# Attention: the reciprocals of the softmax sums in two pieces or in eight

**Profile.** The page is one execution under the profiler, slowest core; times in us unless marked ns, Lnnn a source line. Parts: engine busy times, 40 slices in busy tenths (PEclk is TensorE's granted clock), DMA queues, the critical chain, the costliest instruction groups (busy, mean ns, idle before and its releaser), DMA issues. The chain is left out here.

```text
span 1154.3 us, 22163 instructions
## 1 busy us (share of the span) xinstructions
PE 1064.9 (92%) x8566; PEld 582.3 (50%) x8566; DVE 1002.0 (87%) x1469; ACT 808.4 (70%) x1654; POOL 244.3 (21%) x345
## 2 busy tenths in 40 slices
PE   5997799999999999999999998997899998799995
PEld 4885233333333333333333333334667766688984
DVE  7776999999999999999999999943499998569887
ACT  4452288888888888888888887873568687343443
POOL 6423300000000000000000000102254333665643
PEclk9898599999999999999999999998899998899997
DMA  8595304414422440442244040211134325634321
GB/s 271 152 316 192 56 13 75 67 25 63 67 48 41 75 65 24 65 67 48 41 75 67 26 68 20 84 53 38 63 111 141 116 79 162 195 85 134 102 74 55
DMA packets 87332, 101.55 MB, mean 88 GB/s; under 512 B 21884, under 2 KB 57212, under 8 KB 87228
## 3 DMA queue, kind: packets, MB, share of 16 engines
q1 hardware_dynamic: 86396, 98.56, 35.8%
q10 hardware_dynamic: 832, 1.58, 0.4%
HBM read 55.09 MB, written 43.88 MB: 86 GB/s over the span
## 5 line engine op out<-in xcount | busy, mean ns | idle before, releaser
L663 ACT ACTIVATE prob<-ps_s 128x512 f32<-128x512 f32 x1024 | 555.8, 597 | 124.5 <-PE ps_s L758 107.6
L684 DVE TENSOR_REDUCE maxes<-ps_m 128x2 f32<-128x1024 f32 x512 | 606.7, 1217 | 18.1 <-PE ps_m L747 14.7
L770 PE MATMUL ps_o<-prob,v_ones 128*32 128x256 f32 x4096 | 327.9, 392 | 7.7 <-issue 7.3
L758 PE MATMUL ps_s<-q_stack,k_stack 64*128 64x512 f32 x1024 | 260.5, 499 | 0.0
L747 PE MATMUL ps_m<-k_stack,q_stack 62*128 62x512 f32 x1024 | 219.4, 422 | 17.9 <-DVE maxes L684 14.2
L758 PEld LDWEIGHTS ps_s<-q_stack,k_stack 64*128 64x128 f32 x1024 | 99.0, 184 | 211.3 <-ACT prob L663 187.6
L770 PEld LDWEIGHTS ps_o<-prob,v_ones 128*32 128x32 f32 x4096 | 81.7, 108 | 192.1 <-issue 102.7
L622 POOL COPY v_ones<-v_all 128x512 f32<-128x512 f32 x16 | 9.8, 614 | 530.1 <-PE ps_o L770 530.1
L747 PEld LDWEIGHTS ps_m<-k_stack,q_stack 62*128 62x128 f32 x1024 | 101.1, 192 | 35.2 <-DVE maxes L684 27.8
L405 ACT ACTIVATE p_parts<-ps_qk,cols 128x512 fp32r<-128x512 f32 x32 | 22.0, 687 | 39.2 <-PE ps_qk L450 33.2
L1385 PE MATMUL p_p<-p_hT,w_p 128*128 128x512 f32 x96 | 44.4, 613 | 2.6 <-ACT p_hT L1150 2.6
(11 more groups left out here) (301 smaller groups left out, 1534.7 us busy)
## 6 DMA issues: line engine op xcount, KB each, us to landing
qk_parts<-p_parts SPq DMA_DIRECT2D x32, 512.0 KB, 7.4
q_stack<-qk_parts SPq DMA_DIRECT2D x96, 128.0 KB, 4.7
k_stack<-qk_parts SPq DMA_DIRECT2D x96, 128.0 KB, 7.7
oT<-o_sb SPq DMA_DIRECT2D x32, 256.0 KB, 4.1
x_all<-in_x_dram SPq DMA_DIRECT2D x8, 512.0 KB, 9.9
heads<-oT SPq DMA_DIRECT2D x16, 256.0 KB
inverse<-inverse_sums SPq DMA_DIRECT2D x16, 256.0 KB
out_dram<-x_all SPq DMA_DIRECT2D x7, 512.0 KB, 3.7
```

The costliest lines, as they stand in the source:

```text
L663: act.activation(prob[at % P_RING][:, h], ps_s[:, (GH * at + h) % S_RING], ACT.Exp, scale=HD ** -0.5).then_inc(exp_done, 1)
L684: dve.tensor_reduce(maxes[:, i // 2, i % 2], ps_m[:, i % M_PAIRS], AX.X, ALU.max).then_inc(m_taken, 1)
L758: pe.matmul(ps_s[:, (GH * (UNITS * slot + KT * qc + kt) + h) % S_RING], r32(k_st[slot][rows, pair, kt * P:(kt + 1) * P]), r32(q_st[slot][r ...
L770: ins = pe.matmul(ps_o[32 * h:32 * h + 32, queries], v_st[slot][:, kt, h], prob[(UNITS * slot + KT * qc + kt) % P_RING][:, h, queries], st ...
```

**Starting point.**

| | before |
|---|---|
| median of 3 runs | 1157.17 us (1152.81 to 1157.96) |
| profiled execution, its time | 1156.36 us |
| profiled execution, its span | 1154.3 us |
| TensorE busy with matmuls | 1064.9 us (92%) |
| VectorE busy | 1002.0 us (87%) |
| ScalarE busy | 808.4 us (70%) |
| mean granted clock of TensorE | 0.962 |
| reduction of ps_m (512 of them) | 606.7 us, 1217 ns each |
| the two reciprocals, 96x256 each | 1705 and 1707 ns |

**Computes.**

```python
B, T, C = 4, 1024, 256; NUM_HEADS = 16; HEAD_DIM = 16
qkv = (h @ w_qkv + b_qkv).reshape(B, T, 3, NUM_HEADS, HEAD_DIM)
q, k, v = ...
scores = jnp.einsum('bhqd,bhkd->bhqk', q, k) / np.sqrt(HEAD_DIM)
attn = jax.nn.softmax(scores, axis=-1)
out = jnp.einsum('bhqk,bhkd->bhqd', attn, v)
out = out @ w_out + b_out
```

**Change tried.** The function that inverts a part of the sums now takes one of eight column slices of 64 and is called within the loop of the reductions of group 14, behind reductions 1, 5, 9 and 13 of each half; before, it took one of two slices of 256 and was called behind each half's transpose. SyncE waits for eight pieces.

```diff
                 if inverses:
-                    sp.wait_ge(inverted, 2)
+                    sp.wait_ge(inverted, 8)
                     sp.dma_start(inverses_of(inverse, early, per_head), sums[:]).then_inc(inverse_out, 16)
...
+            def invert(part):
+
+                dve.wait_ge(sums_in, 16)
+                at = slice(part * CHUNK // 8, (part + 1) * CHUNK // 8)
+                dve.reciprocal(sums[:, at], sums[:, at]).then_inc(inverted, 1)
+
             def maxima(g, qc):
                 half = QC * g + qc
                 steps.at(3 * half)
                 for i in range(M_MMS // 2):
                     dve.wait_ge(m_ready, M_MMS // 2 * half + i + 1)
                     dve.tensor_reduce(maxes[:, i // 2, i % 2], ps_m[:, i % M_PAIRS], AX.X, ALU.max).then_inc(m_taken, 1)
+                    if g == NG - 2 and i % 4 == 1:
+                        invert(4 * qc + i // 4)
...
-            def invert(k):
-                dve.wait_ge(sums_in, 16)
-                at = slice(k * CHUNK // 2, (k + 1) * CHUNK // 2)
-                dve.reciprocal(sums[:, at], sums[:, at]).then_inc(inverted, 1)
-
             for it in range(1, 5):
                 for u in range(3):
                     for qc in range(QC):
                         maxima(3 * it + u, qc)
-                        if 3 * it + u == NG - 2:
-                            invert(qc)
```

**Forecast.** TensorE was taken to set the pace, with VectorE nearly level. Waits of -0.1 to +0.3 us and -1.0 us on average for the clock led to a forecast of 1156.0 us, range 1152.5 to 1159.0 us.

**Outcome.** New time over old: 0.9954, so close to no change.

| | before | after |
|---|---|---|
| median of 20 runs each, taken together | 1157.35 us (1152.81 to 1162.35) | 1151.45 us (1149.78 to 1157.79) |
| ratio | | 0.9954, 95% interval 0.9941 to 0.9967 |
| profiled execution, its time | 1156.36 us | 1152.62 us |
| profiled execution, its span | 1154.3 us | 1150.5 us |
| mean granted clock of TensorE | 0.962 | 0.963 |

The kernel became faster by 0.46% (0.33% to 0.59%), which is 5.3 us of 1157.35 (3.8 to 6.8); the two medians lie 5.9 us apart. In a second comparison, beside the last experiment, the ratio was 0.9950 (0.9934 to 0.9967).

The account below looks back on a forecast made before the run.

Parts of the forecast that it names:

- VectorE has only 0.3 us to spare in a half: Stretch of the change: TensorE sets the pace; VectorE idles once per half, 0.31 us, so about 0.3 us is spare.
- the waits are spread and not removed, 2.8 to 3.2 us either way: TensorE's waits for the maxima, 2.9 us together before, return as smaller ones totalling 2.8 to 3.2 us: -0.1 to +0.3 us.
- the small waits that were forecast: TensorE waiting 0.1 to 0.3 us behind most of the eight pieces.
- the 0.6 us behind the closing steps: A longer wait of TensorE, about 0.6 us, behind the closing steps of each half.
- 0.03 us of overhead on each piece: Estimated overhead on each 0.43 us piece on VectorE; the eight take about 3.6 us against 3.4.
- the buffer doesn't absorb a reciprocal behind the closing steps: The two pairs of banks of ps_m don't absorb a 1.71 us reciprocal behind each half; TensorE waits 1.44 us after each.
- a drop of the clock may fall away, worth 1.0 us on average: The drop behind TensorE's second wait loses 1.8 us; smaller waits avoid it with somewhat over half a chance, -1.0 us.
- the inference from the first wait: TensorE's first wait, of the second's length, shows no clock drop behind it, so the wait alone does not make one.
- the earlier inverses are worth nothing: Inverses reach SyncE about 1.7 us earlier, but GpSimd's product is done 20 us before TensorE needs it: no gain.
- eight small waits each bring a drop: Strongest way to slower: each small wait of TensorE brings a clock drop, 12.6 us more, giving 1170 us; 3 in 100.

Follow-up runs that it names:

- the last experiment: Changed kernel with two reciprocals of 96x256 instead of eight pieces, each in the middle of its half, behind reduction 9: 1156.91 us, ratio to the kernel before 0.9978.

**Why the prediction was wrong.**

The main cause of the gain, shown by moving the pieces alone: the reciprocals stand between the reductions and no longer behind the transposes. Behind a transpose 1.6 to 1.8 us of reciprocals come on top of 0.77 us of closing steps, more than the two pairs of banks hold, and TensorE waits 1.44 us; between the reductions each piece of 0.46 us is regained before the next. A half below is the time from one transpose of VectorE to the next, 20.2 us with nothing slipped in. With the same eight pieces in a row behind the transposes the kernel took 1158.33 us beside 1158.69 us for the kernel before, and its two halves were 23.32 us; with the pieces spread they were 20.6 us, and the ratio was 0.9950 to 0.9954. By the profiles about half of the gain is the wait of TensorE itself (each half 21.82 us down to 20.57, 2 x 1.25 = 2.5 us), and half is the drop of the clock that followed five of six such waits (2 x 1.45 = 2.9 us where both are met). The sum is 5.4 us; measured were 5.3 (3.8 to 6.8). How often an execution that was not profiled meets both drops is not shown: the first profile of the kernel before met one, and its stretch was 2.2 us longer than that of the kernel after, which had lost 2.2 us beside GpSimd's product.

- **That VectorE has only 0.3 us to spare in a half: wrong, and this is the step that failed.** The prediction took the one idle time that the timeline prints, 0.31 us. A reduction shows as 1.22 us whether VectorE hurries or waits, but the pace differs: 1.24 us from start to start where it follows TensorE, 1.12 us where it is behind. Sixteen reductions at 1.12 and 0.77 us for the closing steps and the transpose make 18.7 us of a half of 20.2: some 1.5 us to spare, which takes up most of the 4 x 0.46 = 1.84 us of four pieces and leaves 0.3; measured were 0.36. The kernel's own rows had said so, as 11 reductions in 12.90 us are 1.17 each and 5 in 6.18 are 1.24. The Trainium skill, in "Perfetto Trace Analysis" under "Optimizing Scalar/DVE Operations", gives VectorE a fixed data-access overhead in each instruction, about 60 ns on SBUF and 125 ns on PSUM, and says that the profiled latency holds about twice that, as the half for the write's acknowledgement overlaps with the next instruction. The trace agrees in kind and roughly in size: a reciprocal from SBUF shows 0.54 us and costs 0.46, a reduction from PSUM shows 1.22 us and costs 1.12, so 0.08 and 0.1 us overlap.
- **That the waits are spread and not removed, 2.8 to 3.2 us either way: wrong, as it followed from the first.** Four pieces cost a half 0.36 us, 0.7 us in all, instead of 3.2 for the two reciprocals behind the transposes. TensorE's two waits for the maxima of 1.44 us vanished. Of the small waits that were forecast there is a trace: nine of TensorE's steps near the beginnings of the halves took 1.32 to 1.41 us instead of 1.24, where a half otherwise has one such step; the 0.6 us behind the closing steps did not come. The forecast also put 0.03 us of overhead on each piece as an estimate, which no run shows: a piece takes 0.46 us from start to start, a quarter of the large reciprocal's 1.63 us is 0.41, so it is 0.05 us.
- **That the buffer doesn't absorb a reciprocal behind the closing steps: right.** Both waits of 1.44 us came back wherever the work stood there. In the middle of a half, where VectorE has caught up, the same 1.7 us reciprocal lengthened it by only 0.7 to 0.8 us.
- **That a drop of the clock may fall away, worth 1.0 us on average: right in kind, too small.** The profile before showed one drop, and the prediction priced one, at little over half a chance. The kernel with the eight pieces behind the transposes, and the kernel before with GpSimd's products held back, each had a drop in both halves. So the inference from the first wait, that a wait of this length need not bring a drop, held for one wait in six of 1.4 to 1.5 us. Of the eight waits of TensorE of 1.4 to 2.1 us in this stretch, over eight profiles, six were followed by a granted clock of 0.50; where it waited under 0.4 us at a time, no drop came in the stretch. A drop of 3.4 us cost 1.45 us, where the prediction had 1.8. The Trainium skill ("TensorE: Matmul & The Clock Gate", "What's actually happening") says that the clock is gated by how busy the array has been lately; the trace agrees, with 0.50 behind six of the waits and 1.00 ahead of them. It does not show why the clock held behind the other two.
- **That the earlier inverses are worth nothing: nearly right.** TensorE did not wait for the products with them. SyncE began to store the inverses 3.5 us behind the transpose in both kernels (718.75 behind 715.28 before, 716.13 behind 712.66 after), so within the half they did not even go out earlier. But the product's place beside VectorE's closing steps matters: in one execution of the changed kernel a 0.17 us step took 2.39 us beside it, and TensorE waited 2.06 us. The prediction did not look for this. Holding the products back moved neither kernel's time beyond its interval (0.9994 of the kernel before; 0.9949 against 0.9954 and 0.9950), so no run shows it as a large part of the measured gain; 2 us would lie within the intervals.
- **That eight small waits each bring a drop: did not happen.** The small waits that came are under 0.2 us each, and the granted clock was 1.00 in both halves with pieces.
- **The time**: 1156.0 us with a range down to 1152.5 was forecast, 1151.45 us was measured. The forecast's own terms, -1.0 us for the clock and -0.1 to +0.3 us for the waits, put 1157.17 us at about 1156.3. The gain forecast was about 1 us, and the 2.5 us of waits and 1.9 us of clock on top of it were missing.

What stays open: the two reciprocals in the middle of their halves should by the stretch alone have taken 0.8 us more than the spread pieces, and took 3.8 us more by the medians. In the profiles 2.9 of the 4.7 us between the two spans lie over 200 us behind the reciprocals, in unchanged code. The two profiles of the changed kernel are the shortest there (from the 16th scan of VectorE, near 917 us, to the 32nd, near 990 us: 70.4 and 70.5 us, against 71.8 to 73.5 in the six others). Whether this is chance or follows from the change was not settled: the changed kernel with GpSimd's products held back has the same code there and took 72.0 us, with a ratio of 0.9949 all the same. The stretch of the change accounts for the measured gain without it where the kernel before meets both drops and the changed kernel does not lose 2.2 us beside GpSimd's product (87.0 against 81.6 us).

**What to carry to other kernels.**

To read how much an engine has to spare beside the one that sets the pace, compare the distances from start to start where it is behind with those where it follows; the durations and the printed idle times hide small waits in front of each instruction. Work that must be slipped into such an engine goes in pieces smaller than what it regains between them and what the buffer holds, and not next to the other side work of the loop, which here are the closing steps of the half. Where the paced engine is TensorE, a wait of over a microsecond should be priced with a drop of its clock behind it, here 1.45 us on top of 1.6.

**What the runs showed that was not expected.**

- Behind waits of TensorE of only 1.4 to 1.5 us the granted clock fell to 0.50 for 3.4 us in five of six cases; with the reciprocals left out, a wait of 1.96 us was followed by 0.51 over 7 us, which lengthened the half to 23.05 us, and behind one of 2.06 us in the changed kernel it did not fall.
- A small step of VectorE from SBUF to SBUF (128x16) can take as long as GpSimd's product beside it: 2.39 us and 2.30 us instead of 0.17, both times with the product of 2.37 us begun 0.01 and 0.12 us ahead of the step. Reductions out of PSUM beside the same product kept their pace. It is no rarity of this stretch: in all eight profiles a closing step between 122 and 125 us took 2.25 to 2.38 us, while GpSimd added rows of 128x1024. The Trainium skill ("SBUF — State Buffer", "SBUF: two separate sides") describes a port pair that GpSimd and some of VectorE's instructions lock for a whole instruction, whichever starts first, while the other is blocked; the trace agrees, as GpSimd's product began first and both instructions end within 0.1 us of each other.
